# Residual stream on six tiles of 96 tokens instead of eight of 72, and two attention loops written out

### Which function is being tuned?

```python
h = _L0_tok_ref(x, ...)                       # shifted patch tokens, LayerNorm, projection to 192
h = h + _L0_attn_ref(_layernorm(h), ...)      # 12 heads of 16, softmax, relative positions on k and v
h = h + _L0_ffn_ref(_layernorm(h), ...)       # top 2 of 8 experts, SwiGLU 768
h = h + _L1_attn_ref(_layernorm(h), ...)      # random-feature attention, 12 heads, causal cumulative sums
h = h + _L1_ffn_ref(_layernorm(h), ...)       # RMSNorm, causal attention with rope, 12 query and 3 kv heads
                                              # of 64, then RMSNorm, top 2 of 16 experts, SwiGLU 384
```

### What was edited?

`h`, `y`, `rn`, the statistics, the routers' tables and `yg` become [96, 6, ...]: tile i holds tokens 96i to 96i + 95. Norms, routers, scatters, gathers, residual additions, the embedding's matmuls and the three output projections run over six tiles. Transposes still fill two halves of 288 columns, three tiles of 96 each. The attention loops and the projections to q, k, v stay on eight tiles of 72.

An output projection can run when the attention tiles that its 96 tokens touch are done. `DONE[g]` lists the projections that become possible with attention tile g: [], [0], [1], [2], [], [3], [4], [5]. So that they can reach over two attention tiles, `r_aT` and `b_oT` now hold all 576 columns (before: 72, overwritten each step), and as a step may have no projection, which had the wait for that copy, the transposes wait for it by themselves. TensorE's and VectorE's steps of `r` and `b` are written out for g = 0 to 7 in place of the loop. The fillers' numbers are not changed.

```diff
+RT, NR = 96, 6
+DONE = [[i for i in range(NR) if (RT * (i + 1) - 1) // GT == g] for g in range(NG)]
...
-        h = sb("h", [GT, NG, DIM])
-        y = sb("y", [GT, NG, DIM])
+        h = sb("h", [RT, NR, DIM])
+        y = sb("y", [RT, NR, DIM])
...
-        r_aT = stage_sb(r_stack, "r_aT", [128, 2, GT])
+        r_aT = stage_sb(r_stack, "r_aT", [128, 2, TOK])
...
-                    for g in range(NG):
+                    for g in range(NR):
                         nc.gpsimd.indirect_dma_start(
                             out=xs[L], out_offset=bass.IndirectOffsetOnAxis(ap=slot[:, k, g:g + 1], axis=0),
                             in_=(y, rn)[L][:, g, :], in_offset=None).then_inc(sem(p + "sent"), 16)
...
-                for g in range(NG):
+                for g in range(NR):
                     for k in range(2):
                         nc.gpsimd.indirect_dma_start(
                             out=yg[:, k, g, :], out_offset=None, in_=xs[L],
...
-                for g in range(NG):
+                for g in range(NR):
                     o = (g % 2) * 194
-                    mm(PS[0:GT, g // 2, o:o + DIM + 1], xw[:, c, bass.ts(g, GT)], wc[:, c, :],
+                    mm(PS[0:RT, g // 2, o:o + DIM + 1], xw[:, c, bass.ts(g, RT)], wc[:, c, :],
...
-            keep_busy(("ln_stat", 4 * NG), ("ln_inv", 4), ("ln_stat", 5 * NG - 4), ("ln_stat", 5 * NG), ("ln_inv", 5))
+            keep_busy(("ln_stat", 4 * NR), ("ln_inv", 4), ("ln_stat", 5 * NR - 4), ("ln_stat", 5 * NR), ("ln_inv", 5))
...
+                if g > 0:
+                    pe.wait_ge(sem("b_oT"), g)
                 for c in range(6):
                     last = nc.tensor.transpose(PS[:, 2, c * GT:(c + 1) * GT], b_o[:, 2 * c:2 * c + 2, :],
...
-            def proj_b(g):
-                pe.wait_ge(sem("b_oT"), g + 1)
+            def proj_b(i):
+                pe.wait_ge(sem("b_oT"), (RT * (i + 1) - 1) // GT + 1)
...
-                if not first:
-                    proj_b(g - 1)
+                if g > 0:
+                    for i in DONE[g - 1]:
+                        proj_b(i)
             s1_b(0, 0)
-            pipelined(pe, step_b)
+            for g in range(NG):
+                step_b(g, g % 2, g == 0, g == NG - 1)
```

More of the change, by code:

```diff
@@ L669, in _ @@
             nc.vector.tensor_tensor(nmr[:, :], mv[:, :, 0], rstd[:, :], ALU.mult).then_inc(sem("t_inv"), 1)
-            for g in range(NG // 2):
+            for g in range(NR // 2):
                 if g == 0:
@@ L707, in norm @@
                     .then_inc(sem("ln_inv"), 1)
-                for g in range(0, NG, 2):
+                for g in range(0, NR, 2):
                     if rms:
@@ L1061, in square_sums @@
                 pe.wait_ge(sem("t_sq"), c + 1)
[L1062 removed]
+                for g in range(NR):
                     o = (g % 2) * 194
[L1064 removed]
+                    last = mm(PS[0:RT, g // 2, o + DIM + 1:o + DIM + 2], xsq[:, c % 4, bass.ts(g, RT)],
                               wc[:, c, DIM:DIM + 1], start=False, stop=(c == FC - 1), skip_group_check=True)
@@ L1217, in route_pe @@
                 pe.wait_ge(sem("pads"), 12)
-                for g in range(NG):
+                for g in range(NR):
                     for k in range(2):
-                        last = mm(PS[0:GT, 6, g * E:(g + 1) * E], xnT[:, k, bass.ts(g, GT)], RW[L][:, k, :],
+                        last = mm(PS[0:RT, 6, g * E:(g + 1) * E], xnT[:, k, bass.ts(g, RT)], RW[L][:, k, :],
                                   start=(k == 0), stop=(k == 1))
@@ L1281, in _ @@
             pe.wait_ge(sem("l1_in"), 16 * 8)
-            keep_busy(*((f"back{g}", 32) for g in range(2, NG)), ("ln_stat", 3 * NG), ("ln_inv", 3))
+            keep_busy(*((f"back{g}", 32) for g in range(2, NR)), ("ln_stat", 3 * NR), ("ln_inv", 3))
             transpose_xn(3)
@@ L1337, in aT_r @@
                 pe.wait_ge(sem("r_a"), g + 1)
+                if g > 0:
+                    pe.wait_ge(sem("r_aT"), g)
                 for i in range(2):
@@ L1341, in aT_r, with proj_r, step_r @@
                 last.then_inc(sem("r_aT_ps"), 1)
-            def proj_r(g):
-                pe.wait_ge(sem("r_aT"), g + 1)
-                pe.wait_ge(sem("r_h"), g + 1)
-                for i in range(2):
-                    last = mm(PS[0:GT, 4, 0:DIM], r_aT[:, i, :], wO1[:, i, :], start=(i == 0), stop=(i == 1))
+            def proj_r(i):
+                pe.wait_ge(sem("r_aT"), (RT * (i + 1) - 1) // GT + 1)
+                pe.wait_ge(sem("r_h"), i + 1)
+                for k in range(2):
+                    last = mm(PS[0:RT, 4, 0:DIM], r_aT[:, k, bass.ts(i, RT)], wO1[:, k, :], start=(k == 0), stop=(k == 1))
                 last.then_inc(sem("r_proj"), 1)
-            def step_r(g, par, first=False, last=False):
+            def step_r(g):
+                par = g % 2
                 pe.wait_ge(sem("r_p"), g + 1)
-                if not last:
+                if g < NG - 1:
                     qk_r(g + 1, 1 - par)
-                if not first:
+                if g > 0:
                     aT_r(g - 1)
@@ L1458, in step_b @@
                 ins_.then_inc(sem("att_av"), 1)
-                if not first:
-                    proj_b(g - 1)
+                if g > 0:
+                    for i in DONE[g - 1]:
+                        proj_b(i)
             s1_b(0, 0)
-            pipelined(pe, step_b)
+            for g in range(NG):
+                step_b(g, g % 2, g == 0, g == NG - 1)
             oT_b(NG - 1)
-            proj_b(NG - 1)
-            keep_busy(("ln_agg", 6 * NG))
+            for i in DONE[NG - 1]:
+                proj_b(i)
+            keep_busy(("ln_agg", 6 * NR))
             transpose_xn(6, rn)
```

296 lines of the change are left out of this document (142 added, 154 removed).

### Where does the old version spend its time?

How to read it: one execution, slowest core, us unless ns; L and a number is a source line. 1 busy time by engine, 2 the same in 40 slices (tenths; PEclk the granted TensorE clock), 3 DMA queues, 4 the chain that set the end, 5 groups by cost and what they waited for, 6 DMA issues and landing times.

```text
span 716.7 us, 12112 instructions
## 1 busy us (share of the span) xinstructions
PE 577.4 (81%) x4230; PEld 472.8 (66%) x4231; DVE 278.1 (39%) x789; ACT 199.9 (28%) x439; POOL 187.7 (26%) x242
## 2 busy tenths in 40 slices
PE   2697999998669899979379799999998578888910
PEld 1583787876329799979137475778996338777910
DVE  5978324534302122212355466544454401222222
ACT  1012133223103243434126302332214005445500
POOL 6927033400350101000560440450000251212053
PEclk9997969999798999999699798999999597989965
DMA  9968800000010705560162000000000014767211
GB/s 214 249 224 275 231 0 2 0 1 1 15 44 15 212 24 151 136 171 19 41 165 54 0 1 0 1 1 1 1 0 1 12 42 120 185 182 204 66 40 49
DMA packets 23492, 56.44 MB, mean 79 GB/s; under 512 B 4896, under 2 KB 14209, under 8 KB 22345
## 3 DMA queue, kind: packets, MB, share of 16 engines
q0 software_dynamic: 7744, 32.16, 17.1%
q1 hardware_dynamic: 13868, 20.43, 9.7%
q10 hardware_dynamic: 1853, 3.49, 1.9%
HBM read 47.17 MB, written 9.18 MB: 79 GB/s over the span
## 4 chain that ended last, share of the span: by engine, by line
PE 65%; DVE 10%; POOL 8%; DMA 8%; issue 6%; ACT 2%; POOLq 0%; SPq 0%; DVEq 0%; ACTq 0%
PE PS L1263 18%; PE PS L1272 6%; POOL yg L373 4%; POOL xs L358 4%; DMA wd<-in_wd 3%; PE PS L1381 2%; PE PS L1425 2%; DMA bx<-xs 2%; PE PS L1333 2%; DVE wc L629 2%; PE PS L1051 2%; PE PS L1120 2%; PE PS L1130 2%; PE PS L1456 2%; PE PS L1188 2%
## 5 line engine op out<-in xcount | busy, mean ns | idle before, releaser
L1263 PE MATMUL PS<-bxT,wgu 128*128 128x112 f32 x1152 | 148.6, 292 | 19.9 <-issue 12.9
L1263 PEld LDWEIGHTS PS<-bxT,wgu 128*128 128x128 f32 x1152 | 145.0, 208 | 24.6 <-issue 24.4
L858 DVE TENSOR_TENSOR hT<-sg,PS 128x112 f32<-128x112 f32 x144 | 39.1, 271 | 178.3 <-ACT sg L541 178.3
L1051 PE MATMUL PS<-headsel,identb 128*128 128x504 bf16 x292 | 78.2, 431 | 29.8 <-DMA yg<-xs,slot 14.5
L1051 PEld LDWEIGHTS PS<-headsel,identb 128*128 128x128 bf16 x292 | 30.3, 108 | 75.1 <-issue 36.0
L541 ACT ACTIVATE sg<-PS 128x112 f32<-128x112 f32 x144 | 38.1, 264 | 121.4 <-PE PS L1263 121.3
L1272 PE MATMUL PS<-wd,hT 128*112 128x192 f32 x288 | 53.6, 331 | 0.0
L367 POOL DMA_DIRECT2D wgu<-in_wgu x18 | 9.6, 532 | 152.8 <-PE PS L1272 152.8
L373 POOL DMA_INDIRECT yg<-xs,slot x32 | 30.6, 955 | 71.1 <-SPq L277 61.9
L1272 PEld LDWEIGHTS PS<-wd,hT 128*112 128x112 f32 x288 | 45.4, 180 | 1.3
L1075 PE MATMUL PS<-wc,xw 120*72 120x193 f32 x128 | 26.4, 369 | 20.8 <-DVE wc L637 20.8
(11 more groups left out here) (251 smaller groups left out, 942.9 us busy)
## 6 DMA issues: line engine op xcount, KB each, us to landing
wgu<-in_wgu POOLq DMA_DIRECT2D x8, 1152.0 KB, 8.6
wgu<-in_wgu POOLq DMA_DIRECT2D x16, 576.0 KB, 5.3
wd<-in_wd POOLq DMA_DIRECT2D x8, 576.0 KB, 9.7
wd<-in_wd POOLq DMA_DIRECT2D x16, 288.0 KB, 5.5
xs<-zero SPq DMA_DIRECT2D x10, 384.0 KB, 3.7
w<-in_w SPq DMA_DIRECT2D x8, 450.0 KB, 15.4
bx<-xs SPq DMA_DIRECT2D x37, 84.0 KB, 1.9
xs<-yo SPq DMA_DIRECT2D x33, 84.0 KB, 1.8
```

Source lines behind the costliest of these rows:

```text
L858: nc.vector.tensor_tensor(hT[:, c, :], sg[:, c, :], PS[:, GUB[c], BS:2 * BS], ALU.mult)\
L1051: mm(PS[:, bank, 0:7 * GT], identb[:, :], headsel[:, 0:7, :], start=True, stop=True)
L1263: last = mm(PS[:, GUB[c], u * BS:(u + 1) * BS], WGU[L][:, r, k, o:o + 128], bxT[:, k, :], start=(k == 0), stop=(k == 1))
```

### What were the times without the change?

| | us |
|---|---|
| median of 3 runs | 722.77 |
| lowest, highest | 717.56, 725.77 |
| profiled execution, its time | 718.67 |
| its span | 716.7 |

### Did it help?

Change in run time: -5.3%.

The change makes the kernel **faster: 681.38 us median (676.77 to 685.90, 10 runs) against 724.86 (714.90 to 732.64, 10 runs)**, 43.5 us less. The ratio is 0.9471, 95% interval 0.9416 to 0.9526; it is taken from the undisturbed executions alone, so it isn't the quotient of the medians. By the ratio the gain is 38 us (34 to 42). The profiled execution of after took 676.24 us (span 674.6, granted clock 0.897), that of before 718.67 (span 716.7, clock 0.887). The forecast was 35.1 us less, 687 us, with a range of 677 to 702. The time lies inside. Of the terms, the issues, projection b and the sum of the routers came out as worked out. What TensorE's clock did was misjudged in three stages: the experts and loop `r` gained more than forecast, the output projections a lost time, and these partly cancelled.

A forecast was written before the change was run, and what follows sets the result against it. TensorE matmuls led the chain, with GpSimd's indirect-DMA issues high on it. Gains of 37.05 us less 1.9 for larger DMAs gave 35.1, taking the 722.77 us median to 687.7, rounded to 687; range 677 to 702.

The forecast's parts named there:

- Gathers: Expert output rows back to token tiles: four of sixteen GpSimd issues fewer per layer, 10.0 us saved over both layers.
- Scatters: Token rows to experts: four of sixteen issues fewer; 4.95 and at most 4.45 us gained, 9.4 together, using up the fillers' cover.
- Growth of a larger indirect DMA: GpSimd's indirect DMAs with 96 rows instead of 72: 0.04 us dearer each, 48 issues, 1.9 us lost; ends 0 and 15.
- Clock after the wait: First expert blocks: less TensorE idling beforehand means less slow clock, 0.6 us per layer, 1.2 in all; ends 0 and 5.
- Output projections: Three projections with two of eight tiles dropped: 2.0 us (a), 1.4 (`r`), 3.9 (b), sum 7.3, if TensorE ends each step.
- Embedding and norm 1: Embedding matmuls 2.4 us less; embedding's end and first norm 2.3 less, limited by TensorE's fixed number of fillers.
- Other norms: Norms 4 and 5 gain 0.4 us as fillers take over, norm 2 0.35, norms 3 and 6 0.65 each; sum 2.05.
- Routers: Less work per tile, four matmuls fewer and 25% smaller operands: 1.0 us per layer, 2.0 in all.
- Output DMA: Final transfer, outer size now 96: 16 engines instead of 12 could carry it; 0.4 us booked, ends 0 and 0.5.
- Larger and clock-lucky: Rival: indirect DMAs do not grow and both first expert blocks run at 2.4 GHz; 682 us, chance 0.12.
- The sum's own case: The forecast's main case, its summed terms holding: 680 to 694 us, chance 0.59.
- the indirect DMA is paid per row: Rival: scatters and gathers cost by row, so four sets save 4.8 us, not 19.4; gain 22.5, 700 us, chance 0.12.

The follow-up runs named there:

- e4: Kernel after with extra indirect gathers beside its own: 48 or 16 rows in layer 0, 96 rows per token tile in layer 1; 702.93 us.
- e7: Kernel after with GpSimd's clears of `fT` and `r_aT` ahead of the weight DMAs and 24 fillers, not 30, in norms 4 and 5; ratio to before 0.9378, 675.43 us.
- e2: Kernel after with 56 filler matmuls instead of 77 ahead of each layer's first expert block; ratio to before 0.9378, 681.10 us.
- e1: Kernel before with 98 filler matmuls instead of 77 ahead of each layer's first expert block; ratio to before 0.9953, 721.09 us.
- e8: Kernel after with four fillers ahead of output projections a, 16 ahead of loop `r`, clears ahead of weight DMAs, 24 fillers in norms 4, 5; ratio 0.9264, 667.87 us.
- e9: Kernel after with four fillers ahead of output projections a, clears ahead of weight DMAs, 24 fillers in norms 4 and 5; ratio to before 0.9244, 672.83 us.
- e11: Kernel after with extra indirect gathers beside its own: 72 and 24 rows in layer 0, 64 rows in layer 1; 708.72 us.
- e10: Kernel before, 8 tiles of 72, with four fillers ahead of output projections a, clears ahead of weight DMAs, 24 fillers in norms 4, 5; ratio 0.9931, 717.15 us.
- e5: Kernel after with four filler matmuls in TensorE's idle 1.0 us ahead of output projections a; ratio to before 0.9379, 671.61 us.
- e12: Kernel after once more, unchanged, for a second profile; ratio to before 0.9439, 681.83 us.
- e3: Kernel after with 8 tiles of 72 rows again, keeping the written-out loops and the wide `r_aT` and `b_oT`; ratio to before 1.0076, 727.78 us.

### Why was the prediction right or wrong?

**Gathers: right.** Layer 1 gained 5.46 us where 4 x 1.255 = 5.02 were forecast, the rest being 12 issues cheaper by 0.036. In layer 0 the issues gave 5.4, but with norm 3 only 4.1 were left, because the last gather landed 1.1 us later than before and the clear of `fT` fell on `tmpg`.

**Scatters: right, a little low.** 5.24 us in each layer (4.95 and 4.45 forecast). The issues are cheaper, and the gap from the transpose to the first matmul is 0.3 us shorter.

**Growth of a larger indirect DMA: wrong in sign.** Each is 0.01 to 0.04 us cheaper, not 0.04 dearer; nearly flat, as the direct DMAs had it. The Trainium skill, "DMA: Bandwidth & Descriptors", section on the anatomy of a SWDGE DMA, says that many descriptors can be emitted before their cost shows; e4 agrees, where 96 rows cost 0.06 us more than 16.

**Clock after the wait: the step that failed most.** I booked 1.2 us for both first blocks and nothing for later ones. Of the 11.4 us the first blocks gave 2.2 + 2.5 = 4.7 and the two `wd` blocks 3.2. The two waits for `wd` are shorter (idle 3.34 and 3.67 us before, 2.69 and 2.93 after) and give 1.4, three later blocks of layer 1 together 0.7; 1.4 in layer 1 are not resolved to a row. The row on which I leant, 612.71, is a gap behind busy matmuls that lost its clock; behind the 77 fillers the clock mostly held. Kernels with 5 us of idle time had a slow first block in eight of eight cases; with the cover used up or filled, 15 of 20 were at the upper level. The `wd` blocks were slow in 7 of 8 cases with 8 tiles and in 6 of 20 with 6. Why they should know of the tiles is **open**: idle time doesn't decide it (3.6 us with a fast block in e7, 2.6 with a slow one in e4). For the idle time as the cause of the first blocks' part speaks e2: with 6 tiles both of its first blocks are slow, and 4 of 18 in the other kernels. It is one profile, and its time (681.10 us) shows no loss, so the cause is likely and not shown. That filling the idle time alone is not enough is shown by e1.

The Trainium skill, "TensorE: Matmul & The Clock Gate", Part 1, says that one kernel shows different numbers of slow matmuls from run to run; e8 against e9, which have the same code up to there, agrees, with 3.1 us.

**Output projections: b right, r right in its steps, a wrong.** b gained 3.82 (3.9). The two steps of `r` without a projection take 3.14 and 3.09 us (393.91 to 397.05 and 408.52 to 411.61 in the chain) instead of 3.79, which saves 1.4, as forecast; the other 2.2 us of the loop are its shorter time at the lower clock (its second group of four matmuls 1.67 instead of 3.15) and were not forecast. They are luck of this profile: in e7, e9 and e11 the loop takes 41.2 to 42.9 us, longer than the 39.8 of before. For a, the term itself was right at equal clock (2.06 in e9 against e10); what I left out was that the idle microsecond ahead of it could lose the clock. The stage lost 3.7 us, 5.7 off the forecast, and e5 gives them back. VectorE never became the bound in either loop. Timeline of after, steps of `r`, TensorE without a bracket throughout:

```profile
400.03 0.87 PE L1339 MATMUL PS<-wO,r_aT 128*96 128x192 f32 x4
400.74 1.61 PE L1322 MATMUL PS<-r_qz,r_k 128*72 128x432 f32 x4
402.19 0.29 PE L1330 MATMUL PS<-ident,r_a 72*96 72x72 f32 x2
402.32 1.68 PE L1350 MATMUL PS<-vr,r_p 72*72 72x17 f32 x24
```

**Embedding and norm 1: too high.** The embedding gave 1.4 of 2.4; its end scatters by 3.5 us between two profiles of the same code (after, e12), so this isn't settled. The end and norm 1 gave 1.5 of 2.3 in every profile (15.74 us with 8 tiles, 14.24 with 6). VectorE's work did shrink by 2.2, but `tmpg` takes 1.55 us now, where it took 0.60:

```profile
59.97 5.21 POOL L329 MEMSET wgu<- 32x6144 f32 x1
...
63.66 1.55 DVE L706 COPY tmpg<-mv 96x6 f32<-96x6 f32 x1
```

It ends with GpSimd's clear, which doesn't move with the tiles. I had named TensorE's fillers as the cover; it was GpSimd.

**Other norms.** Norms 4 and 5 lost 0.2 where 0.4 were to be gained: the fillers took over, as the step said, but their first part ran at the lower clock in both kernels, and in after a little longer (granted clock 0.82 against 0.96 in the fifth and sixth microsecond). Chain of after:

```profile
421.66 8.55 PE PS L1040 x30
```

against 8.37. The gap of 0.33 is gone. Norm 6 gave 0.47 (0.65); norms 2 and 3 lost 0.1 and 0.3 where 0.35 and 0.65 were to be gained; "zero" for `r_aT`'s clear was wrong by 0.8 (e3). **Routers: right only in sum,** 2.1 (2.0): layer 0 gave 0.6 and layer 1 1.6, where I had said 1.0 each.

**Output DMA: 1.3 against 0.4.** Window of after:

```profile
670.00:671.00 1.00, 0.00 (x0) 0.00 (x0) 0.00 (x0) 0.00 (x0) 0.00 (x0) 0.50 0.94 235
```

0.94 of 16 engines, where the earlier trace rows have 0.73: this is the transfer on all 16, as the rule of the Trainium skill ("DMA: Bandwidth & Descriptors", section on why a semaphore is incremented by 16) had it, and the trace agrees. But from the issue to the end e4 and e11 take 7.3 and 7.2 us with the same transfer, and before 7.2; the other kernels with 6 tiles take 5.8. The last packet of the transfer ends 5.05 us after the issue in before and 4.88 in after. So the engines give 0.2 of the 1.3, within my range; the other 1.1 comes behind the last packet, and what it is stays open.

**The rivals.** "Larger and clock-lucky", 682 us, given 0.12, is where the median lies, though by another path: more from the clock in the experts and less from it in the projections. The sum's own case was 680 to 694 and holds it too; by the ratio the time would be 686. That the indirect DMA is paid per row: no (e4, e11). That fillers take the small terms: in norms 2, 4 and 5, but not in the total. Straight code that starves: no (e3).

### What carries over to other kernels?

Count the issues of an indirect DMA from GpSimd, not its rows: here each costs GpSimd 1.16 us from start to start at 16 rows and 1.22 at 96, and fewer, larger tiles pay at once where the chain waits on them. Before counting a stage as shorter, look at what has a fixed length beside it: fillers of a fixed number and another engine's clears took back 0.8 to 1.9 us each time. And price every idle microsecond of TensorE by the stage behind it: four filler matmuls ahead of one stage were worth 5.7 us in it. Last, take a stage's length from several profiles before explaining it: one loop took 35.8 to 42.9 us here with the same matmuls.

### What did the runs show of the hardware that I had not expected?

- An indirect gather of 72 rows holds GpSimd longer (0.94 to 0.955 us) than one of 96 (0.91 to 0.93) or 64 (0.91), and one of 16 rows hardly less (0.85).
- One idle microsecond ahead of a stage can leave TensorE at 1.2 GHz for all of its 11.9 us although the engine is busy throughout, granted clock 0.50; it did so in seven of seven profiles with 6 tiles, for most or all of the stage, and in one of three with 8.
- A copy of 96 x 6 elements on VectorE took 1.87 us beside a clear on GpSimd of 32 x 2304 and 0.17 without it.
- Two executions with the same code to that point differ by 3.1 us in one expert stage by the clock's level alone (e8, e9).
